# A two-layer graph network on one core: full gathers, inputs of two units at once, and no drain of TensorE's pipe

## The diff under test

All five gathers of a unit take 128 rows (three rows more than a tile has edges), in both loops. In the first loop basis and one-hot are made for two units at once (units 0 and 1, 2 and 3, and 4 alone), the sums of a pair are copied by one ScalarE instruction of 128 partitions and turned by three transposes instead of six. In the second loop the inputs are made for two units at once, VectorE's wait for `summed` ahead of the products goes, ScalarE copies the harmonics by pair and the relative destinations by batch, and the drain after each group of radial matmuls gives way to a semaphore on the last matmul.

```diff
-FULL_0, FULL_1 = (0, 1, 2, 3), (0, 2, 4)
+FULL_0, FULL_1 = tuple(range(G)), tuple(range(G))
...
+    FLAT_AT = [u0 + n - 1 for u0, n in FOLDS]
...
             def build(g, i, u):
                 s = u
-                f = factors[:, u * G:(u + 1) * G, :]
-
-                dve.wait_ge(summed, last_round(g, u))
-                dve.tensor_tensor(basis[s].rearrange("e t (a b) -> e t a b", b=3),
...
-                dve.tensor_tensor(hot[s][:, :, :], window_ps.unsqueeze(1).to_broadcast([EP, G, WINDOW]),
...
-                dve.wait_ge(basis_ready, done(g, u))
+                u0, n = FOLDS[FOLD_OF[u]]
+                if u == u0:
+                    tiles = slice(u * G, (u + n) * G)
+                    f = factors[:, tiles, :]
+
+                    dve.wait_ge(summed, last_round(g, u + n - 1))
+                    dve.tensor_tensor(bases[:, tiles, :].rearrange("e t (a b) -> e t a b", b=3),
+                                      f[:, :, 0:3].unsqueeze(3).to_broadcast([EP, n * G, 3, 3]),
+                                      f[:, :, 3:6].unsqueeze(2).to_broadcast([EP, n * G, 3, 3]), ALU.mult).then_inc(basis_ready, 1)
+                    dve.tensor_tensor(hots[:, tiles, :], window_ps.unsqueeze(1).to_broadcast([EP, n * G, WINDOW]),
+                                      rel_s[:, :, :].rearrange("e u j -> e (u j)")[:, tiles].unsqueeze(2).to_broadcast([EP, n * G, WINDOW]), ALU.is_equal)
+                    dve.wait_ge(basis_ready, g * KF + (FOLD_OF[u] + 1))
...
             def sum_edges(g, u):
                 s = u
-                pe.wait_ge(hot_ready, done(g, u))
                 pe.wait_ge(spread_ready, done(g, u))
 
-                pe.wait_ge(flat_ready, last_round(g, u))
+                if u == FOLDS[FOLD_OF[u]][0]:
+                    pe.wait_ge(flat_ready, g * KF + (FOLD_OF[u] + 1))
...
-                for w in range(n):
-                    for c in range(3):
-                        last = pe.transpose(fold_ps[k][0:CH + 1, c, w * WINDOW:(w + 1) * WINDOW], flat[u0 + w][:, c * CH:c * CH + CH + 1],
-                                            ident[0:WINDOW, 0:WINDOW])
+                for c in range(3):
+                    last = pe.transpose(fold_ps[k][0:CH + 1, c, :], flat[k][:, c * CH:c * CH + CH + 1], ident[0:n * WINDOW, 0:n * WINDOW])
...
-                    act.wait_ge(summed, done(g, u) + CREDIT)
-                    act.wait_ge(folded, g * KF + (FOLD_OF[u] + 1))
-                    act.activation(flat[u][:, :], sums_ps[u][:, 0:K + 1], ACT.Copy).then_inc(flat_ready, 1)
+                def flatten(g, k):
+
+                    u0, n = FOLDS[k]
+                    act.wait_ge(summed, done(g, u0 + n - 1) + CREDIT)
+                    act.activation(flat[k][:, :], sums_all[0:n * WINDOW, k, 0:K + 1], ACT.Copy).then_inc(flat_ready, 1)
...
+            def copy_rho(k, i):
+
+                u0, n = PAIRS[k]
+                here, tiles = slice(u0 * G, (u0 + n) * G), bass.ds(i * (U * G) + u0 * G, n * G)
+                act.activation(rho5[:, here, 0:3], rho_t[:, tiles, :], ACT.Copy)
+                act.activation(rho5[:, here, 3:5], rho_t[:, tiles, 0:2], ACT.Copy).then_inc(rho_ready[k], 1)
...
                     for j in range(tiles):
-                        pe.matmul(radial[h][:, j, 0:R], hidden[s][:, (j0 + j) * EP:(j0 + j + 1) * EP], w2p[:, :], start=True, stop=True)
-                    pe.drain().then_inc(radial_ready[h], 1)
+                        last = pe.matmul(radial[h][:, j, 0:R], hidden[s][:, (j0 + j) * EP:(j0 + j + 1) * EP], w2p[:, :], start=True, stop=True)
+                    last.then_inc(radial_ready[h], 1)
...
+            def inputs_a(g, k):
+
+                u0, n = PAIRS[k]
+                tiles = slice(u0 * G, (u0 + n) * G)
+                VEC = [EP, n * G, 3, MUL]
+                comp = rows_all[0:EP, tiles, :].rearrange("e t (k w) -> e t k w", w=16)
+                dve.wait_ge(rho_ready[k], g + 1)
+                for u in range(u0, u0 + n):
+                    dve.wait_ge(rows_landed[u], (g + 1) * (16 * G))
+                dve.tensor_tensor(dots[:, 0:n * G, :, :], comp[:, :, 1:4, 0:MUL], rho5[:, tiles, 0:3].unsqueeze(3).to_broadcast(VEC), ALU.mult)
...
                 if h == 0:
-                    dve.wait_ge(inputs_ready, done(g, u))
-                    dve.wait_ge(summed, freed(g, u))
+                    dve.wait_ge(inputs_ready, g * KP + (PAIR_OF[u] + 1))
...
-                        if not last or u + 1 < U:
-                            gn, un = place(g, u + 1)
-                            i_n = place(i, u + 1)[0]
-                            ahead = True
-                        else:
-                            ahead = False
+                        gn, un = place(g, u + 1)
+                        ahead = un in (0, 2, 4) and not (last and un == 0)
```

More of the change, by code:

```diff
@@ L234, in spline_layer @@
         spread = [shared[0:EP, n * A:(n + 1) * A].rearrange("e (t k) -> e t k", k=K + 1) for n in range(DEEP)]
+        hots = shared[0:EP, DEEP * A:DEEP * (A + H)].rearrange("e (t w) -> e t w", w=WINDOW)
         hot = [shared[0:EP, DEEP * A + n * H:DEEP * A + (n + 1) * H].rearrange("e (t w) -> e t w", w=WINDOW) for n in range(DEEP)]
-        flat = ring("flat", [WINDOW, K + 1], n=DEEP)
+        flat = [sbuf(f"flat{k}", [n * WINDOW, K + 1]) for k, (_, n) in enumerate(FOLDS)]
         HALVES = [((n % 2) * WINDOW, (n % 2 + 1) * WINDOW) for n in range(DEEP)]
@@ L241, in spline_layer @@
         dst_s = sbuf("dst_s", [EP, U, G], I32)
+        rel_s = sbuf("rel_s", [EP, U, G])
         pos_s = sbuf("pos_s", [EP, U, G * 2])
@@ L269, in spline_layer @@
         window_ps = own_ps[0:EP, 0:WINDOW]
+        bases = own_ps[0:EP, WINDOW:WINDOW + 9 * G * DEEP].rearrange("e (t k) -> e t k", k=9)
         basis = [own_ps[0:EP, WINDOW + n * 9 * G:WINDOW + (n + 1) * 9 * G].rearrange("e (t k) -> e t k", k=9) for n in range(DEEP)]
@@ L280, in spline_layer @@
         rows_landed = [sem(f"l0_rows_landed{n}") for n in range(U)]
-        basis_ready, spread_ready, hot_ready, near_ready = sem("basis_ready"), sem("spread_ready"), sem("l0_hot_ready"), sem("near_ready")
+        basis_ready, spread_ready, near_ready = sem("basis_ready"), sem("spread_ready"), sem("near_ready")
         summed, sums_ready, msg_ready, added = sem("summed"), sem("sums_ready"), sem("l0_msg_ready"), sem("l0_added")
@@ L429, in prepare @@
                 tiles = bass.ds(i * UG, UG)
-                rel = rel_t[:, tiles].rearrange("e (u j) -> e u j", j=G)
+                rel = rel_s[:, :, :]
                 pos = pos_s[:, :, :].rearrange("e u (j c) -> e (u j) c", c=2)
@@ L441, in prepare @@
                 chain(dve.tensor_scalar(pos, pos, 2.0, -1.0, ALU.mult, ALU.add), 2)
+                dve.tensor_copy(rel_t[:, tiles].rearrange("e (u j) -> e u j", j=G), rel)
                 dve.tensor_scalar(f[:, :, :, 0], pos, -1.0, 0.0, ALU.mult, ALU.max)
@@ L466, in build @@
                 s = u
-                f = factors[:, u * G:(u + 1) * G, :]
-                dve.wait_ge(summed, last_round(g, u))
-                dve.tensor_tensor(basis[s].rearrange("e t (a b) -> e t a b", b=3),
-                                  f[:, :, 0:3].unsqueeze(3).to_broadcast([EP, G, 3, 3]),
-                                  f[:, :, 3:6].unsqueeze(2).to_broadcast([EP, G, 3, 3]), ALU.mult).then_inc(basis_ready, 1)
-                dve.tensor_tensor(hot[s][:, :, :], window_ps.unsqueeze(1).to_broadcast([EP, G, WINDOW]),
-                                  rel_t[:, bass.ds(i * UG + u * G, G)].unsqueeze(2).to_broadcast([EP, G, WINDOW]), ALU.is_equal
-                                  ).then_inc(hot_ready, 1)
-                dve.wait_ge(basis_ready, done(g, u))
+                u0, n = FOLDS[FOLD_OF[u]]
[9 more added lines that the diff above has]
+                    dve.wait_ge(basis_ready, g * KF + (FOLD_OF[u] + 1))
                 dve.wait_ge(rows_landed[u], g * (16 * G) + 16 * G)
@@ L605, in fold @@
                 u0, n = FOLDS[k]
-                pe.wait_ge(flat_ready, done(g, u0 + n - 1) + CREDIT)
+                pe.wait_ge(flat_ready, g * KF + (k + 1 + KF))
                 pe.wait_ge(sums_ready, g * KF + (k + 1))
                 pe.sem_inc(folds_begun, 1)
-                for w in range(n):
-                    for c in range(3):
-                        last = pe.transpose(fold_ps[k][0:CH + 1, c, w * WINDOW:(w + 1) * WINDOW], flat[u0 + w][:, c * CH:c * CH + CH + 1],
-                                            ident[0:WINDOW, 0:WINDOW])
+                for c in range(3):
+                    last = pe.transpose(fold_ps[k][0:CH + 1, c, :], flat[k][:, c * CH:c * CH + CH + 1], ident[0:n * WINDOW, 0:n * WINDOW])
                 last.then_inc(folded, 1)
@@ L671, in _ @@
                     act.activation(nodes[0:NP, j0 * C:j0 * C + steps * P], root_ps[(m - 1) % 2][0:NP, 0:steps * P], ACT.Copy).then_inc(root_used, 1)
-            act.sem_inc(flat_ready, CREDIT)
+            act.sem_inc(flat_ready, KF)
             act.sem_inc(sums_ready, KF)
```

(70 more changed lines are left out.)

## The program it belongs to

```python
# layer 0, per edge: 9 basis weights from edge_attr_2, 32 channels of the source node
basis = einsum('ea,eb->eab', b[:, 0], b[:, 1]).reshape(E, 9)
messages = einsum('ek,ei,kio->eo', basis, x[src], weight)
out = zeros.at[dst].add(messages) / max(degree, 1) + x @ root_w.T + root_b
...
# layer 1, per edge: 384 radial weights from a scalar, harmonics of a 3-vector
R = relu(abs_distances[:, None] @ w1 + b1) @ w2 + b2
Y = spherical_harmonics(rel_vec)
Fj = features[src]
# for every pair of blocks (8 scalars, 8 vectors) and every lf:
acc = acc + norm * einsum('euv,ef,evi,ofi->euo', R_k, Y_lf, F_j, C)
out = zeros.at[dst].add(msg)
```

## Baseline

| | |
|---|---|
| time, median of 3 | 10997.39 us (10992.29 to 10999.65) |
| profiled execution | 11013.71 us, span 11011.9 us |
| mean granted TensorE clock | 0.776 |
| PE busy | 7553.7 us (69%) |
| DVE busy | 6021.8 us (55%) |
| ACT busy | 2729.1 us (25%) |
| POOL busy | 6581.3 us (60%) |

### One profiled run, no edit

One profiled execution on the slowest core, in us unless ns is written; L12 is line 12 of the kernel. 1 busy time (PEld: TensorE's weight loads), 2 busy tenths in 40 slices (PEclk: granted clock), 3 DMA queues, 4 the chain that ended last, 5 costly groups with the idle time before them and its releaser, 6 DMA issues. The chain is left out here.

```text
span 11011.9 us, 126395 instructions
## 1 busy us (share of the span) xinstructions
PE 7553.7 (69%) x31138; PEld 3687.5 (33%) x31138; DVE 6021.8 (55%) x15302; ACT 2729.1 (25%) x6973; POOL 6581.3 (60%) x6409
## 2 busy tenths in 40 slices
PE   5556665555566655566777777777777777777777
PEld 2222222222222222223333333333333333333334
DVE  4333333333333333345667666666666666666667
ACT  1000000000000000003333333333333333333333
POOL 6666666666666666664555555555555555555554
PEclk7666666666666666667888888888888888888888
DMA  1111111111111111112222222122222222222221
GB/s 27 13 13 13 13 13 13 13 13 13 13 13 13 13 13 13 13 12 55 44 44 45 45 44 44 42 44 44 42 44 45 44 44 44 44 44 44 44 44 42
DMA packets 676797, 337.02 MB, mean 31 GB/s; under 512 B 564239, under 2 KB 611914, under 8 KB 676524
## 3 DMA queue, kind: packets, MB, share of 16 engines
q0 software_dynamic: 245760, 210.52, 11.1%
q10 hardware_dynamic: 20480, 102.42, 3.8%
q1 hardware_dynamic: 410537, 23.86, 2.6%
HBM read 327.83 MB, written 6.40 MB: 30 GB/s over the span
## 5 line engine op out<-in xcount | busy, mean ns | idle before, releaser
L601 PE MATMUL sums_all<-shared 125*64 125x289 f32 x6400 | 2255.1, 515 | 1882.5 <-issue 1877.5
L172 POOL DMA_INDIRECT rows<-table_dram,idx_a x1920 | 2027.4, 1056 | 1670.5 <-DVE prods L1016 1079.5
L172 POOL DMA_INDIRECT rows<-in_x,idx_a x1920 | 1919.2, 1000 | 1349.1 <-DVE shared L478 798.3
L900 PE MATMUL radial_y<-w2p,hidden 128*125 128x384 f32 x2560 | 1267.8, 628 | 1223.7 <-issue 1189.2
L601 PEld LDWEIGHTS sums_all<-shared 125*64 125x64 f32 x6400 | 944.3, 166 | 2977.9 <-issue 2663.3
L172 POOL DMA_INDIRECT rows<-table_dram,idx_b x1280 | 1355.2, 1059 | 950.2 <-DVE prods L1016 601.9
L910 PE MATMUL sums_ps<-prods,hot 125*64 125x272 f32 x12800 | 1749.3, 422 | 190.6 <-issue 189.6
L470 DVE TENSOR_TENSOR own_ps<-factors 125x45 f32<-125x45 f32 x640 | 135.2, 211 | 2938.4 <-remote 2670.1
L172 POOL DMA_INDIRECT rows<-in_x,idx_b x1280 | 1278.7, 999 | 390.2 <-issue 388.7
L870 ACT ACTIVATE hot<-window,rel_t 125x64 f32<-125x64 f32 x3200 | 832.3, 335 | 2486.9 <-PE sums_ps L910 2244.5
L900 PE MATMUL radial_x<-w2p,hidden 128*125 128x384 f32 x3840 | 1410.9, 504 | 33.7 <-ACT hidden L865 33.0
(11 more groups left out here) (151 smaller groups left out, 4978.9 us busy)
## 6 DMA issues: line engine op xcount, KB each, us to landing
dist_ab<-in_edge_weight ACTq DMA_DIRECT2D x128, 468.8 KB
dist_ab<-in_edge_weight ACTq DMA_DIRECT2D x128, 312.5 KB
rows<-in_x,idx_a POOLq DMA_INDIRECT x1920
rows<-table_dram,idx_a POOLq DMA_INDIRECT x1920
rows<-in_x,idx_b POOLq DMA_INDIRECT x1280
rows<-table_dram,idx_b POOLq DMA_INDIRECT x1280
vec_s<-in_edge_attr SPq DMA_DIRECT2D x129, 36.6 KB
idx_a<-in_src SPq DMA_DIRECT2D x257, 7.3 KB
```

Of the source, the lines that this page charges most:

```text
L172: pool.indirect_dma_start(out=rows[u][0:n, j, 0:width], out_offset=None, in_=table, in_offset=bass.IndirectOffsetOnAxis(ap=idx[u // 3][0:n ...
L601: last = pe.matmul(sums_ps[s][:, 0:K + 1], hot[s][:, j, :], spread[s][:, j, :], start=(j == 0), stop=(j == G - 1))
L900: pe.matmul(radial[h][:, j, 0:R], hidden[s][:, (j0 + j) * EP:(j0 + j + 1) * EP], w2p[:, :], start=True, stop=True)
```

## Measured

The kernel now needs 0.84% more time.

The changed kernel takes 11083.97 us, the median of 9 runs (11061.89 to 11112.61), against 10992.21 us of the kernel before in 10 runs (10980.53 to 11003.71). The ratio is 1.0084, with a 95% interval of 1.0071 to 1.0097: slower by 0.8%, where 10590 us, 3.7% less than before, were forecast.

A forecast was written before the change was run, and what follows sets the result against it. The prediction took GpSimd's gather cadence to bound the first loop, and VectorE's wait for the drained radial_x to hold up the second. 10997 - 90 - 320 = 10587, so about 10590 us, range 10200 to 10900.

The forecast's parts named there:

- Full gathers save 0.24 us a unit in the first loop: First loop: one short gather per unit made full removes about 154 us; part turns into waiting for VectorE, leaving 90 us.
- the cadence of issue: First loop, 1000 to 4500 us: gathers and their issue gaps take 2928 of 3500 us; GpSimd waits for VectorE only 571 us.
- In the second loop cheaper gathers are worth nothing: Second loop: two short gathers per unit are removed, but GpSimd already waits there, so the gain is nothing.
- The drains and inputs give 0.5 us a unit: Second loop: about 0.35 us from VectorE's wait without the drain, 0.15 us from making inputs; 320 us over 640 units.
- The long stops stay: Second loop: TensorE's occasional stops of about 5 us remain, as the drain is not their cause in most units.
- The strongest way to slower: Both loops: pairs hold VectorE and GpSimd 1.5 us more each, costing 770 us against 410 won; 11360 us; chance of slower 0.08.
- some hundred us for their going: Second loop: if the long stops go too, some hundred us more are won, the low end of the range.

## Looking back

### Why the prediction was wrong

The main cause of the loss is the full gathers, those of 128 rows in place of 125. (A unit is five tiles with their five gathers; each loop has 640.) Put alone into the kernel before they cost 0.82% (11075.42 us), as much as the whole change with its 0.84%; with short gathers put back into the changed kernel it beat the kernel before by 0.6% (10633.65 against 10695.31 us). Both loops are bound by stops: when GpSimd issues gathers without a pause, TensorE and SyncE come almost to a halt. With about 1.5 us between the fives of gathers in place of 0.3 us, in both loops, the changed kernel took 9772.98 us, 8.6% under the kernel before in its session. The pause removes the stops, and so shows that dense gathers make them. Why cheaper gathers make them dearer is shown only in part: put alone into the kernel before, full gathers made the stops of the second loop longer (the 189 units over 10 us took 13.00 us on average, against 12.46 us for 205) and not more frequent.

- **Full gathers save 0.24 us a unit in the first loop, about 90 us in the end.** This step failed. The gathers did become cheaper, by 124 us between 1000 and 4500 us, and GpSimd's wait for VectorE grew by 128 us. I took the cadence of issue (2928 of 3500 us) for the bound. What bounds the loop is when the sums come back from TensorE, 35.2 to 35.6 us after a run of 25 gathers began (medians), in every kernel without pauses in that loop, whether the issue took 30.9 or 32.3 us. The profile's duration of a gather is not the whole of it. The Trainium skill, "Perfetto Trace Analysis", section "DMA Instruction — SWDGE (GPSIMD)", says that the end it shows is the end of making the descriptors, not of moving the data. The trace agrees: in the changed kernel with the short pause the last gather for two units ends at 7003.99 us, and VectorE's wait for those rows ends at 7005.56 us.
- **In the second loop cheaper gathers are worth nothing, as GpSimd already waits there.** This failed too, and decided the sign: they cost. With full gathers alone the second loop took 5998.7 us against 5930.5 us. Only where idle time of 2.45 us between the fives had removed the stops were they worth something: the changed kernel was then 335 us ahead of the kernel before with its short gathers (10502.94 and 10838.04 us), by estimate 307 us of it from the gathers (2 x 0.24 us x 640). An engine that waits still sets how densely its work is packed once it is released.
- **The drains and inputs give 0.5 us a unit, 320 us.** The local sizes were right, or too small. VectorE's wait ahead of a unit's first product fell from 1.95 to 1.56 us (942.2 / 484 and 751.6 / 482). The five input operations fell from 1.38 us a unit to about 1.07 us, 0.3 us where I had 0.15. But the waits came back elsewhere: between 6000 and 10500 us VectorE's wait ahead of adding the unit's sums grew from 244.7 to 514.0 us, more than the 191 us that the first product gained. With short gathers the whole of it, with the first loop's pairs, was worth 0.6% (10633.65 against 10695.31 us). Without stops and with full gathers it is worth 18 us (9772.98 against 9790.73 us), since the gathers then set the pace.
- **The long stops stay, as the drain does not cause them.** The drain was indeed innocent: they remain without it. But they did not stay as they were. Units of the second loop over 10 us rose from 205 to 287, a third of the loop and then nearly half. Treating an unexplained wait of 5 us as a constant was the largest mistake: the stops were the bound in both loops, and the forecast added savings beside them. It allowed some hundred us for their going; with them gone the changed kernel was 1102 us faster (9772.98 against 10874.61 us).
- **The strongest way to slower is that pairs join VectorE's waits, 11360 us.** The sign was right and the reason wrong: the first loop's pairs alone cost 0.14% (11000.55 against 10987.86 us). The way to slower that mattered, denser gathers, was not among my rivals.

What stays open: what a gather occupies for so long, and why TensorE and SyncE suffer from it and VectorE does not. That SyncE's register instructions are slowed too, to 0.7 us each, speaks against a wait for data alone; whether the two engines lack instructions or something else was not tested. A rate of 1.42 us for each gather fits the first loop's 35.4 us for 25; in the second loop it fits the latest releases, 14.0 to 14.8 us after runs of ten began, but a third to nearly half came earlier, at 10 to 14 us. The short pause brings five gathers to 7.5 us, just over 5 x 1.42 = 7.1 us, but a pause that stays below that rate was not tried, so a needed rest and a rate are not told apart. Nor is it shown how the runs of ten or more add up to exactly 0.8% in one session and 1.7% in another.

### What to carry to other kernels

An engine that waits at the end of a long burst of indirect gathers is not the bound, and nor is it free: before making its instructions cheaper, look at what the other engines do during the burst. Stops marked "issue" on TensorE, together with SyncE's loads some 4 us apart, ask for an experiment with idle time between the gathers. Here 1.5 us between every five, in both loops, won 8.6%, where every other kernel stayed within 2% of the kernel before. The pause has to be short: 2.45 us between the fives of the second loop made the kernel before, with its short gathers, 1.3% slower, though the stops were gone. A wait that the profile does not explain is to be explained before a saving is added beside it.

### What the runs showed of the hardware

- A gather of 128 rows holds GpSimd for 0.94 us, one of 125 rows for 1.19 us. The software queue's packets fell from 245,760 to 204,800 with full gathers: 32 for a full gather, and 53.3 for a short one ((245,760 - 4480 x 32) / 1920). The Trainium skill, "DMA: Bandwidth & Descriptors", section "Why a DMA increments its semaphore by 16 and not by 1", says that a transfer is spread over the largest number of engines up to 16 that divides the outer size of both its sides, with an exception for some direct copies issued by GpSimd. By that rule 128 rows use 16 engines and 125 use 5. The traces show the packets and the dearer issue, not the engines.
- About 15 us into an unbroken run of gathers in the first loop, TensorE's matmul records come 1.4 to 2.1 us apart, against 0.2 us, and SyncE's loads 3.5 to 4.2 us apart, against 0.5 to 0.8 us with 1.5 us of idle time between the fives of gathers. Not only loads are slowed but register moves too: from 1000 to 4500 us 1039 of SyncE's 1809 instructions take 0.65 to 0.75 us, and 65 of 1860 with that idle time. VectorE, ScalarE and GpSimd show nothing of the kind. Sums whose matmuls had started by 2516.82 us were seen by VectorE at 2533.10 us.
- DMA share is no sign of it: it is 0.22 in the stop at 2518 us and 0.12 at 2510 us, where TensorE runs freely.
- The stop also halves TensorE's clock: six radial_x matmuls take 4.20 us behind it, at a granted clock of 0.50 to 0.52 (1.2 GHz), and 2.20 us at 2.4 GHz.
- With five gathers and then 1.45 to 1.50 us without one the stops are gone, and the same kernel takes 9772.98 us in place of 10874.61 us.
